# Between attention and the experts: ids from the table sum, a last batch routed in two parts, matmuls added as filler

**Profiler page.** One profiled execution on the slowest core, in us unless ns is written; L12 is line 12 of the kernel. 1 busy time (PEld: TensorE's weight loads), 2 busy tenths in 40 slices (PEclk: granted clock), 3 DMA queues, 4 the chain that ended last, 5 costly groups with the idle time before them and its releaser, 6 DMA issues. The chain is left out here.

```text
span 746.8 us, 15426 instructions
## 1 busy us (share of the span) xinstructions
PE 703.7 (94%) x4429; PEld 622.3 (83%) x4429; DVE 617.6 (83%) x1520; ACT 452.8 (61%) x787; POOL 268.6 (36%) x236
## 2 busy tenths in 40 slices
PE   7899999999999999999999836999999999999993
PEld 6688888888888888888888725999999999989992
DVE  5576787987997887889878882999999999989993
ACT  3444445436445445445464424898888889888982
POOL 4421222313222323223133321454354545455552
PEclk8999999999999999999999956999999999999997
DMA  6310211213204103112120128586877778685761
GB/s 190 141 57 1 84 57 57 90 54 116 84 0 141 56 0 142 57 41 100 57 106 8 57 69 284 170 273 183 284 221 253 235 237 258 212 288 168 235 183 58
DMA packets 35746, 99.14 MB, mean 133 GB/s; under 512 B 9595, under 2 KB 15101, under 8 KB 33664
## 3 DMA queue, kind: packets, MB, share of 16 engines
q1 hardware_dynamic: 29504, 86.09, 34.7%
q0 software_dynamic: 6208, 12.67, 5.4%
HBM read 90.83 MB, written 14.48 MB: 141 GB/s over the span
## 5 line engine op out<-in xcount | busy, mean ns | idle before, releaser
L536 POOL DMA_INDIRECT row_sb<-rows,tok x50 | 55.4, 1107 | 125.6 <-DVE xn L1200 68.0
L1273 PE MATMUL ps_pv<-v_hl,pt_hi 128*128 128x512 f32 x256 | 93.3, 399 | 0.7 <-DVE pt_lo L931 0.7
L649 ACT ACTIVATE probs<-ps_s,neg_max 128x1536 f32<-128x1536 f32 x32 | 49.4, 1545 | 68.5 <-DVE neg_max L926 68.5
L478 POOL TENSOR_TENSOR v_hl<-v_raw,v_hl 128x1024 fp32r<-128x1024 f32 x18 | 43.3, 2409 | 110.4 <-ACT v_hl L620 110.4
L1265 PE MATMUL ps_s<-xt_hi,k_hi 128*128 128x256 f32 x276 | 79.3, 287 | 2.3 <-DVE xt_lo L1190 2.3
L1266 PE MATMUL ps_s<-xt_lo,k_hi 128*128 128x256 f32 x276 | 79.2, 287 | 0.0
L1267 PE MATMUL ps_s<-xt_hi,k_lo 128*128 128x256 f32 x276 | 79.1, 286 | 0.0
L1231 DVE TENSOR_TENSOR v_hl<-x_both,v_hl 128x512 fp32r<-128x512 f32 x92 | 63.3, 688 | 16.9 <-ACT v_hl L796 16.9
L787 ACT ACTIVATE x_both<-ps_s,vec 128x256 f32<-128x256 f32 x138 | 57.4, 467 | 32.3 <-PE ps_s L1267 32.3
L657 ACT ACTIVATE pt_hi<-ps_a 128x512 fp32r<-128x512 f32 x63 | 37.5, 595 | 61.7 <-PE ps_a L1346 61.3
L478 POOL TENSOR_TENSOR k_lo<-k_raw,k_hi 128x1024 fp32r<-128x1024 f32 x18 | 43.5, 2419 | 86.7 <-ACT k_hi L620 86.7
(11 more groups left out here) (252 smaller groups left out, 2205.0 us busy)
## 6 DMA issues: line engine op xcount, KB each, us to landing
x<-in_keys_src SPq DMA_DIRECT2D x24, 512.0 KB, 5.0
k_raw<-in_keys_src SPq DMA_DIRECT2D x24, 512.0 KB, 5.1
v_raw<-in_vals_src SPq DMA_DIRECT2D x24, 512.0 KB, 7.0
k_raw<-in_keys_src SPq DMA_DIRECT2D x9, 1024.0 KB, 4.9
v_raw<-in_vals_src SPq DMA_DIRECT2D x9, 1024.0 KB, 4.8
rows<-row_sb SPq DMA_DIRECT2D x7, 1032.0 KB, 4.4
h_sb<-in_vals_src SPq DMA_DIRECT2D x12, 512.0 KB, 6.2
probs<-in_vals_src SPq DMA_DIRECT2D x12, 512.0 KB, 7.2
```

Of the source, the lines that this page charges most:

```text
L478: pool.tensor_tensor(*args, ALU.subtract).then_inc(ctx_lo_ok, 1)
L536: pool.indirect_dma_start(out=g[par][:, k, :], out_offset=None, in_=rows[:, :], in_offset=bass.IndirectOffsetOnAxis(ap=tok[par][:, k:k + 1 ...
L1273: return pe.matmul(bank[:], ahi, b_hl.rearrange("p n d -> p (n d)"), start=first, stop=last)
```

**Timings so far.**

| what | value |
|---|---|
| time, median of 3 runs (lowest, highest) | 747.52 us (745.61, 748.54) |
| profiled execution: its own time, and its span | 748.51 us, 746.8 us |
| mean granted TensorE clock | 0.968 |
| TensorE busy, whole span | 703.7 us (94%) |
| VectorE busy, whole span | 617.6 us (83%) |
| TensorE busy and granted clock, 410 to 420 us | 10.00 us, 1.00 |
| the same, 420 to 430 us | 7.66 us, 1.00 |
| the same, 430 to 440 us | 3.96 us, 0.62 |
| the same, 440 to 454.4 us | 2.59 us, 0.50 |
| the same, 454.4 to 460 us | 5.55 us, 0.53 |
| the same, 460 to 470 us | 9.14 us, 1.00 |
| the same, 470 to 480 us | 10.00 us, 1.00 |

**Reference program.**

```
x = x + attention(layernorm(x), keys and values from ctx and from layernorm(x))
h = layernorm(x)                                   # 4096 tokens x 256
aff = h @ centroids.T                              # 4096 x 8
e = argmax(aff); a = sigmoid(aff[e])               # one expert and one gate per token
xn = layernorm(h) * ln_g[e] + ln_b[e]
y = h + relu(xn @ w1[e].T + b1[e]) @ w2[e].T + b2[e]
out = x + a * y + (1 - a) * h
```

**Modification.** The table starts at NO_TOKEN (now 4096 rather than 8192) in place of zero, and the token numbers count from -NO_TOKEN, so that the sum of the table and the last batch's share is the id itself. The last batch's routing and third normalisation are done for its first three tiles and then for the fourth, each with its own bank, semaphore counts and stores; the gates are calculated after the table work, and stored by themselves. The last piece of the context's remainder on GpSimd, and its high part on ScalarE, come earlier in the last batch. The first gather takes its ids from the table of ids without a copy. TensorE gets 6 matmuls of 512 columns ahead of the last table fill, 14 behind it and 8 behind the first turn of rows; their result is read by nothing.

```diff
 ROW = REST + D
-NO_TOKEN = 2 * TOKENS
+NO_TOKEN = TOKENS
 LN_EPS = 1e-5
...
         table = sb("table", [P, E * RANKS])
-        empty = ht[:, 0, 0:E * RANKS]
         ids = sb("ids", [P, E * RANKS], I32)
...
-        def aff_bank(b):
-            return ps_s[:, 2, 0:QT * E] if is_last(b) else ps_ma[:, 0:QT * E]
+        def aff_bank(b, tiles=range(QT)):
+            if not is_last(b):
+                return ps_ma[:, 0:QT * E]
+            return ps_s[:, 2, 0:QT * E] if tiles == first_tiles else ps_s[:, 1, DC * P:DC * P + QT * E]
...
         top_step = Steps(sem("top_step"), 5)
+        last_step = Steps(sem("last_step"), 5)
         rank_step = Steps(sem("rank_step"), 6)
...
             last_rows = rows[LAST * S:].rearrange("(p t) w -> p t w", p=P)
-            sp.wait_ge(row_ok, B)
-            sp.dma_start(last_rows[:, :, REST:], row_sb[:, :, REST:]).then_inc(rows_out, 16)
-            sp.wait_ge(norm_ok, QT * B)
+            for tiles_no, ts in enumerate((slice(0, QT - 1), slice(QT - 1, QT))):
+                sp.wait_ge(row_ok, B + tiles_no)
+                sp.wait_ge(norm_ok, QT * LAST + ts.stop)
+                sp.dma_start(last_rows[:, ts, REST:], row_sb[:, ts, REST:]).then_inc(rows_out, 16)
+                sp.dma_start(last_rows[:, ts, 0:GATE], row_sb[:, ts, 0:GATE]).then_inc(rows_out, 16)
             sp.wait_ge(gate_ok, B)
-            sp.dma_start(last_rows[:, :, 0:REST], row_sb[:, :, 0:REST]).then_inc(rows_out, 16)
+            sp.dma_start(last_rows[:, :, GATE:REST], row_sb[:, :, GATE:REST]).then_inc(rows_out, 16)
...
-            sp.wait_ge(aff_ps, B)
+            sp.wait_ge(aff_ps, B + 1)
             load_vec(0, 0)
...
             load_vec(1, 1)
-            sp.wait_ge(row_ok, B)
+            sp.wait_ge(row_ok, B + 1)
             sp.wait_ge(norm_ok, QT * B)
...
             tiles(sp, tile_body)
-            sp.wait_ge(rows_out, 16 * (B + 1))
+            sp.wait_ge(rows_out, 16 * (B + 4))
             for k in range(HALVES):
...
             pool.memset(acc[:], 0.0).then_inc(made, 1)
-            pool.memset(table[:], 0.0).then_inc(made, 1)
+            pool.memset(table[:], float(NO_TOKEN)).then_inc(made, 1)
             pool.memset(row_sb[:], 0.0).then_inc(made, 1)
...
             pool.iota(iota_r[:], pattern=[[0, QT], [1, RANKS]], base=0, channel_multiplier=0, **kw).then_inc(made, 1)
-            pool.iota(tok_no[:], pattern=[[1, QT]], base=1, channel_multiplier=QT, **kw).then_inc(made, 1)
+            pool.iota(tok_no[:], pattern=[[1, QT]], base=-NO_TOKEN, channel_multiplier=QT, **kw).then_inc(made, 1)
             pool.iota(thr[:], pattern=[[0, E], [TILE, MAXT]], base=0, channel_multiplier=0, **kw).then_inc(made, 1)
...
                 ctx_lo(b + 1, 1 - par, 2)
+                if is_last(b):
+                    ctx_lo(b + 1, 1 - par, 3)
                 if later:
                     put_ids(b - 1)
-                ctx_lo(b + 1, 1 - par, 3)
-
-            def residual(b, par):
-
-                pool.wait_ge(h_ok, QT * (b + 1))
+                if not is_last(b):
+                    ctx_lo(b + 1, 1 - par, 3)
+
+            def residual(b, par, ts=slice(0, QT)):
+
+                pool.wait_ge(h_ok, QT * b + ts.stop)
                 pool.wait_ge(rows_out, 16 * b)
-                pool.tensor_tensor(row_sb[:, :, REST:], x1[par][:], h_sb[:], ALU.add).then_inc(row_ok, 1)
+                pool.tensor_tensor(row_sb[:, ts, REST:], x1[par][:, ts], h_sb[:, ts], ALU.add).then_inc(row_ok, 1)
...
             batches(pool, body)
-            residual(LAST, LAST % 2)
+            residual(LAST, LAST % 2, slice(0, QT - 1))
+            residual(LAST, LAST % 2, slice(QT - 1, QT))
...
             pool.wait_ge(ids_ok, 1)
-            pool.wait_ge(rows_out, 16 * (B + 1))
+            pool.wait_ge(rows_out, 16 * (B + 4))
...
-                if isinstance(j, int) and j == 0:
-                    col = 0
-                else:
-                    col = pool.value_load(meta[0:1, 1, bass.ds(j, 1)], min_val=0, max_val=E * RANKS - HALVES)
+                col = pool.value_load(meta[0:1, 1, bass.ds(j, 1)], min_val=0, max_val=E * RANKS - HALVES)
                 settle(pool, settled)
...
-            def gather(j, par, k):
+            def gather(j, par, k, ids_of=None):
                 if some(2 * (j - 2) + k + 1):
                     pool.wait_ge(resid_ok, 2 * (j - 2) + k + 1)
-                pool.wait_ge(tok_ok, j + 1)
-                settle(pool, settled)
+                if ids_of is None:
+                    pool.wait_ge(tok_ok, j)
+                    ids_of = tok[par]
+                    settle(pool, settled)
                 pool.indirect_dma_start(
                     out=g[par][:, k, :], out_offset=None, in_=rows[:, :],
-                    in_offset=bass.IndirectOffsetOnAxis(ap=tok[par][:, k:k + 1], axis=0),
+                    in_offset=bass.IndirectOffsetOnAxis(ap=ids_of[:, k:k + 1], axis=0),
                     bounds_check=TOKENS - 1, oob_is_err=False).then_inc(gathered[par][k], 16)
...
-            first_ids(0, 0)
-            gather(0, 0, 0)
-            gather(0, 0, 1)
+            gather(0, 0, 0, ids)
+            gather(0, 0, 1, ids)
             pool.wait_ge(meta_ok, 1)
...
-            def normalised(b):
-
-                act.wait_ge(shift_ok, b + 1)
+            def normalised(b, tiles=range(QT), part=0):
+
+                act.wait_ge(shift_ok, b + part + 1)
                 if some(16 * b):
                     act.wait_ge(rows_out, 16 * b)
-                for t in range(QT):
+                for t in tiles:
                     act.activation(row_sb[:, t, 0:D], h_sb[:, t], ACT.Identity, bias=shift[:, t:t + 1],
...
                         proj_hi(b + 1, 1 - par, m)
+                if is_last(b):
+                    ctx_hi(b + 1, 1 - par, 3)
                 p_hi(b, 3, 0, ps_a)
...
                         normalised(b - 1)
-                else:
-                    ctx_hi(b + 1, 1 - par, 3)
...
             ln(1, LAST + 1, last_tile)
+            ln(2, LAST, first_tiles)
             turned_h_last(2)
-            ln(2, LAST)
-            gate(LAST)
-            normalised(LAST)
+            normalised(LAST, first_tiles)
+            ln(2, LAST + 1, last_tile)
+            normalised(LAST, last_tile, 1)
+            act.wait_ge(last_step.sem, last_step.per + 2)
+            act.activation(ea[:], top[:, :, 0], ACT.Exp, scale=-1.0).then_inc(gate_exp, 1)
...
-            def ln3_scale(b):
+            def ln3_scale(b, tiles=range(QT), part=0):
...
                     dve.wait_ge(norm_ok, QT * b)
-                refine(2, b)
-                dve.scalar_tensor_tensor(out=shift[:], in0=mv[2][:, :, 0], scalar=-1.0, in1=rstd[2][:],
+                refine(2, b + part, tiles)
+                u = slice(tiles[0], tiles[-1] + 1)
+                dve.scalar_tensor_tensor(out=shift[:, u], in0=mv[2][:, u, 0], scalar=-1.0, in1=rstd[2][:, u],
                                          op0=ALU.mult, op1=ALU.mult).then_inc(shift_ok, 1)
...
                 s(dve, dve.tensor_tensor(hot[:], iota_e[:], top_f[:, :, None].broadcast_to([P, QT, E]), ALU.is_equal))
+
+            def last_top(tiles, part):
+
+                s = last_step
+                s.begin(part)
+                u = slice(tiles[0], tiles[-1] + 1)
+                dve.wait_ge(aff_ps, LAST + part + 1)
+                s(dve, dve.tensor_copy(aff[:, u].rearrange("p t e -> p (t e)"),
+                                       aff_bank(LAST, tiles)[:, tiles[0] * E:(tiles[-1] + 1) * E]))
+                for t in tiles:
+                    ins = dve.max(top[:, t], aff[:, t])
+                s.count(ins)
+                dve.wait_ge(s.sem, s.per * part + s.n)
+                for t in tiles:
+                    ins = dve.max_index(top_i[:, t], top[:, t], aff[:, t])
+                s(dve, ins)
+                s(dve, dve.tensor_copy(top_f[:, u], top_i[:, u, 0]))
+                ins = dve.tensor_tensor(hot[:, u], iota_e[:, u], top_f[:, u, None].broadcast_to([P, len(tiles), E]),
+                                        ALU.is_equal)
+                s.count(ins)
...
             ln2(LAST + 1, LAST, par, last_tile)
-            for t in range(1, QT):
-                h_stats(LAST, t)
-            variance(2, LAST, LAST)
-            top_expert(LAST)
-            ln3_scale(LAST)
+            h_stats(LAST, 1)
+            h_stats(LAST, 2)
+            variance(2, LAST, LAST, first_tiles)
+            last_top(first_tiles, 0)
+            h_stats(LAST, 3)
+            variance(2, LAST + 1, LAST, last_tile)
+            ln3_scale(LAST, first_tiles)
+            last_top(last_tile, 1)
+            ln3_scale(LAST, last_tile, 1)
             read_ranks(LAST)
             ranks(LAST)
-            gates(LAST)
             low_ranks(LAST)
...
             add_table(LAST - 1)
+            gates(LAST)
...
             link(dve.tensor_tensor(over[:], cnt[:, :, None].broadcast_to([P, E, MAXT]), thr[:], ALU.is_gt))
-
-            add_table(LAST)
```

(26 more changed lines are left out.)

**After the run.** The kernel needs nearly the same time, 0.39% more.

The changed kernel takes 750.88 us (749.32 to 752.76) against 747.52 us for the kernel before: ratio 1.0039, 95% interval 1.0024 to 1.0054. It is slower by 2.9 us by that ratio; the two medians lie 3.4 us apart. The profiled execution took 751.04 us, with a span of 749.3 us, a mean granted clock of 0.976 and TensorE busy for 712.6 us (95%).

A forecast was written before the change was run, and what follows sets the result against it. A chain of short VectorE operations before the first gather was taken as the bound. Terms -1.8 -0.8 -1 +3 gave -0.6 us, the store adding 0 to 1, the clock perhaps returning 0.5: 747.0 us, range 744.5 to 749.5.

The forecast's parts named there:

- TensorE is busy without a gap: Behind the first expert matmul near 454 us: what the first gather gains or loses goes through to the end.
- Moving the context remainder forward frees VectorE, 1.8 us.: Before the first gather: VectorE's normalisation, 3.10 us for three tiles beside GpSimd's subtraction, gets about 1.8 us back.
- Routing in two parts costs about 3 us.: Before the first gather: more short VectorE steps, about 2 us, plus a wait for ScalarE's normalisation; about 3 us lost.
- The ids come 0.8 us earlier.: Before the first gather: the ids lose a table addition, a comparison and the list copy, about 0.8 us on VectorE.
- The late store of the gates may eat what the dropped copy gives.: Just before the first gather: the later gate must be stored first, which may eat the dropped list copy's about 1 us.
- The filler brings nearly nothing.: Around the first tile: lower clock costs about 2 us, hidden behind ScalarE's 5.94 us weights wait; may give 0.5 us.
- The prediction's fast case: Store no limit, second routing part overlaps: first gather 2 us earlier, higher clock adds 2 us, giving 743.4 us.

**Why the prediction was wrong.**

The main cause of the slowdown is a store that looks harmless: the change stores the gates by themselves, as 512 pieces of 16 bytes, and the expert stage behind it then runs about 2.4 us longer, because some later gathers land late and TensorE waits for them. The expert stage is measured here between two of ScalarE's splits of weights, in the first period of the loop and 22 periods later. Six kernels with such pieces had an expert stage of 266.2 us on average (265.1 to 268.2), five without them 263.8 us (263.3 to 264.2); TensorE waited 3.2 and 0.8 us for rows in it. In the kernel with neither the split routing nor the filler, which is faster than the kernel before (746.34 us, ratio 0.9973), the change's five stores alone gave 749.3 us (1.0021), and cutting off the gates' store alone 748.84 us (1.0007). Four stores without small pieces cost nothing (746.66 us, 0.9969). In the changed kernel with the gates calculated early, going back to two stores brought 750.65 down to 748.04 us (1.003 to 0.999).

**The step that failed** was that behind the first gather TensorE is busy without a gap, so that what the first gather gains or loses goes through to the end. Its sum took the expert stage as fixed and priced the gates' store only by its landing ahead of the first gather, at 0 to 1 us. The profile after showed otherwise: the second half of tile 9's gather, 109 us behind the first gather, took 6.8 us in place of 5.6, and TensorE waited 1.40 us for it; it waited 1.01 us more for tile 18's at 670.89 us. The waits for rows rose by 1.2 us in the two profiles (1.2 to 2.4 us), of the 1.4 us by which the stage grew (263.7 to 265.1). At the first gather the sum was nearly right: counted from the last matmul of attention it started 0.45 us later than before (19.54 against 19.09 us), where the forecast had it close to unchanged.

The other steps:

- *Moving the context remainder forward frees VectorE, 1.8 us.* It did: the three tiles' normalisation went from 3.10 to 1.06 us, 2.04 us. The Trainium skill, "SBUF — State Buffer", section "SBUF: two separate sides", says that the port pair which VectorE and GpSimd share is held as an exclusive lock, and that the other engine blocks. The trace agrees: 3.10 us beside GpSimd's subtraction and 1.06 us without it.
- *Routing in two parts costs about 3 us.* The sign was right, the size a little high. Counted from the last matmul of attention, VectorE reads the ranks after 11.73 us with the split, 9.55 us without it: 2.2 us, 1.10 us of which are a wait for ScalarE, busy normalising the first three tiles. This takes all that the freed normalisation gave, 1.9 us here (11.42 us in the kernel before).
- *The ids come 0.8 us earlier.* The chain became shorter by a little more: from the read of the ranks to the ids it was 4.81 us in place of 5.78, 0.97 us. That the ids also came 0.81 us earlier in the profile's time (443.08 against 443.89 us) is chance, as the split, the moved remainder and the end of attention go into that too.
- *The late store of the gates may eat what the dropped copy gives.* It did: the gather started 2.58 us behind the ids' end, 1.47 us in the kernel before, and 0.98 us with the gates calculated early. But that kernel took 750.65 us against 750.88 (ratios 1.003 and 1.0039, whose intervals overlap): most of the time went elsewhere.
- *The filler brings nearly nothing.* In the kernel before it gave 749.54 us, ratio 1.0013 (0.9997 to 1.0029); the changed kernel without it took 751.2 against 750.88 us. Put into the kernel before, it lifted the granted clock from 0.50 to 0.77 between 440 and 450 us, and ScalarE then waited 6.72 us for the second tile's weights in place of 5.94. The prediction's fast case, 2 us from the gather and 2 us from the clock, would be 743.5 us rather than its 743.4; neither came.

Put together by the ratios: 0.27% gained by the earlier remainder, the shorter chain of the ids and the dropped copy; 0.17% lost by the split routing and the filler together (0.9973 to 0.999, whose intervals overlap); 0.40% lost by the five stores (0.999 to 1.003); and a last 0.09% for the late gates, too little to be told from chance. The forecast of 747.0 us was close to what the change does without its stores (748.04 us with the gates early), and the result left its range, 744.5 to 749.5 us, by the stores.

How the small pieces slow transfers that come so much later stays open, and so does whether their size does it or their number: they add 528 packets to SyncE's queue, and no kernel had that many added pieces of a larger size. What the runs show is that the pieces need be neither a store nor near the experts: 512 pieces of 16 bytes loaded at the very start of the kernel, more than 500 us ahead, into a buffer that nothing reads, made tile 9's second gather land in 6.7 us in place of 5.4 and took 748.55 us (1.0002 against 0.9973). The Trainium skill, "DMA: Bandwidth & Descriptors", section "Specifications", puts full rate at transfers of 512 bytes or more, and says that below this the DMA engine does read-modify-write. The runs agree that the added 16-byte pieces cost time, but most of it lies in the expert stage: at the transfer itself the gates' store delayed the first gather by 0.6 us where it was added alone (16.91 in place of 16.30 us behind the last matmul of attention), and the stage grew by 2.1 us (263.8 to 265.9).

**What to carry to other kernels.**

Before a store is cut up so that a part of it can leave earlier, look at the size and the number of its pieces: here 512 pieces of 16 bytes cost 0.3 to 0.5%, as much as all the rest of the change could give (0.27%) or more. Where a step is argued to act only up to some point, compare the stages behind that point too, by marks that both kernels have, before the cause is sought where the edit is. And a routing that is split to overlap pays for each short step again in the one queue that runs it, and can come to wait for another engine there: 2.2 us here, 1.10 of them a wait for ScalarE.

**What the runs showed of the hardware that was not expected.**

Adding 512 pieces of 16 bytes can slow transfers that begin long after they have landed. With them ahead in the kernel, whether 110 or 550 us, the load of the bias row that runs beside tile 9's second gather (128 pieces of 1 KB) landed in 4.5 to 5.9 us (in the four kernels whose records tell) where it took 3.3 to 3.8 us without them, and the gather in 6.6 to 7.1 us where it took 5.4 to 5.8. In the packet records the bias pieces took 0.20 to 0.29 us each on average in the six kernels with the small pieces, 0.05 to 0.07 us in the five without. Most other gathers of the stage were not slower, only some of them, above all those of tiles 9 and 18 (5.3 to 5.9 us without, 5.8 to 7.0 us with, for tile 18). Nor is every transfer slower: beside tile 3's second gather the bias pieces took 0.10 to 0.19 us each without the small pieces and 0.05 to 0.09 us with them. So the small pieces also shift which transfers are slow; no run shows by what rule.

The granted clock can be lifted at no gain: with 28 matmuls of filler it was 0.83 from 440 to 450 us, in the same kernel without them 0.50, and the time was the same within the noise (750.88 and 751.2 us).
